# Cast copies at other steps of layer 0, and two gathers issued ahead of a weight slab

**Trace summary.** One profiled execution on the slowest core, in us unless ns is written; L12 is line 12 of the kernel. 1 busy time (PEld: TensorE's weight loads), 2 busy tenths in 40 slices (PEclk: granted clock), 3 DMA queues, 4 the chain that ended last, 5 costly groups with the idle time before them and its releaser, 6 DMA issues.

```text
span 2262.6 us, 56402 instructions; the slowest of 8 cores (2221.4 to 2262.6 us)
## 1 busy us (share of the span) xinstructions
PE 2051.1 (91%) x20842; PEld 1285.5 (57%) x20842; DVE 998.0 (44%) x2384; ACT 1458.3 (64%) x1561; POOL 702.9 (31%) x833
## 2 busy tenths in 40 slices
PE   3699999998899996678899989989999999999999
PEld 2244444444455543336566666666776667666667
DVE  4755555575122231884444344345333333333323
ACT  3434444431122222763898889889999999999983
POOL 3100000035345453313453353434213232222324
PEclk9899999999899998899999999999999999999999
DMA  9787888999797884873213322312253222322236
GB/s 214 198 158 159 166 151 153 131 139 247 243 298 250 260 232 168 261 245 103 64 38 101 90 65 74 111 55 76 72 140 93 57 82 62 95 67 76 58 117 202
DMA packets 141494, 315.22 MB, mean 139 GB/s; under 512 B 22614, under 2 KB 71766, under 8 KB 137260
## 3 DMA queue, kind: packets, MB, share of 16 engines
q0 software_dynamic: 34096, 127.25, 27.8%
q1 hardware_dynamic: 95756, 163.64, 23.1%
q10 hardware_dynamic: 11376, 20.71, 2.4%
HBM read 377.91 MB, written 117.18 MB: 219 GB/s over the span
## 4 chain that ended last, share of the span: by engine, by line
PE 77%; DVE 7%; DMA 5%; ACT 4%; issue 4%; DVEq 2%; another core or an unknown queue 1%; POOL 1%; ACTq 0%; SPq 0%; POOLq 0%
PE pbH L1511 12%; PE pbH L915 11%; PE pbH L1457 11%; PE pbH L1525 10%; PE pbH L1487 6%; PE pbH L1496 5%; PE pbH L523 4%; PE pbH L500 4%; PE pbH L443 3%; PE pbH L1483 3%; PE pbH L527 2%; PE pbH L900 1%; DMA wq_b<-wqT 1%; PE pbH L1461 1%; ACT sexp L1586 1%
## 5 line engine op out<-in xcount | busy, mean ns | idle before, releaser
L1586 ACT ACTIVATE sexp<-pbH,ebs 128x1024 bf16<-128x1024 f32 x1024 | 1069.6, 1115 | 96.5 <-PE pbH L1511 53.7
L1525 PE MATMUL pbH<-va,sexp 128*128 128x65 bf16 x8192 | 339.4, 194 | 26.8 <-DVE att L1666 17.6
L1511 PE MATMUL pbH<-qx,kx 64*128 64x512 bf16 x2048 | 321.3, 388 | 24.1 <-ACT sexp L1586 20.5
L1525 PEld LDWEIGHTS pbH<-va,sexp 128*128 128x128 bf16 x8192 | 318.1, 98 | 42.4 <-issue 32.2
L1457 PE MATMUL pbH<-xn,wqk_b 128*128 128x256 bf16 x2048 | 271.0, 276 | 2.9 <-SPq L275 2.2
L929 ACT CAST yb<-pbH 128x1024 bf16<-128x1024 f32 x79 | 79.9, 1012 | 287.2 <-PE pbH L915 164.6
L1457 PEld LDWEIGHTS pbH<-xn,wqk_b 128*128 128x128 bf16 x2048 | 184.5, 98 | 129.3 <-issue 108.5
L915 PE MATMUL pbH<-wsl,xgT 128*128 128x512 bf16 x1024 | 232.7, 381 | 3.7 <-DMA wsl<-wb,widx 3.0
L1331 POOL TENSOR_TENSOR sqs<-kx 128x256 bf16<-128x256 bf16 x128 | 78.5, 614 | 424.7 <-DVE kx L1605 418.1
L630 ACT ACTIVATE sg<-pbH 128x1024 bf16<-128x1024 f32 x64 | 65.5, 1024 | 169.7 <-PE pbH L500 169.7
L915 PEld LDWEIGHTS pbH<-wsl,xgT 128*128 128x128 bf16 x1024 | 97.9, 98 | 111.0 <-issue 5.9
(11 more groups left out here) (248 smaller groups left out, 2902.0 us busy)
## 6 DMA issues: line engine op xcount, KB each, us to landing
wb<-Wr POOLq DMA_DIRECT2D x16, 2048.0 KB, 23.7
yd<-yb ACTq DMA_DIRECT2D x79, 256.0 KB
xr<-x1f SPq DMA_DIRECT2D x64, 256.0 KB
out<-xo SPq DMA_DIRECT2D x64, 256.0 KB, 2.4
xn<-x SPq DMA_DIRECT2D x20, 512.0 KB, 5.5
x1d<-xn SPq DMA_DIRECT2D x20, 512.0 KB, 12.1
ohl<-wqkv SPq DMA_DIRECT2D x40, 256.0 KB
x1p<-x1d SPq DMA_DIRECT2D x18, 512.0 KB
```

The lines of the kernel that those rows point to most:

```text
L1511: m = e.matmul(out=K.pb[2 * (t % 3) + half][:], lhsT=K.kx[rows, u % 2, lay, jb * 128:(jb + 1) * 128], rhs=K.qx[rows, u % 2, lay, c * TC:(c ...
L1525: m = e.matmul(out=K.pb[6][:, i * 66:i * 66 + 65], lhsT=K.sexp[:, t % 4, half * 512 + i * 128:half * 512 + (i + 1) * 128], rhs=K.va[:, (u ...
L1586: e.activation(out=K.sexp[:, t % 4, :], in_=K.pbH[t % 3][:, 0:1024], func=AF.Exp, bias=K.ebs[:, u % 2, 4 * h + c:4 * h + c + 1]).then_inc( ...
```

**Old kernel.**

- time of three executions: 2258.85, 2259.26, 2491.97 us (median 2259.26)
- the profiled execution: its own time / span in the trace: 2264.2 us / 2262.6 us (core 0, the slowest)
- spans of the cores: 2221.4 to 2262.6 us
- PE busy: 2051.1 us, 91% of the span
- DVE / ACT / POOL busy: 44% / 64% / 31%
- PE MATMUL L443 (queries), x512: 119.8 us, 392 ns each
- PE MATMUL L915 (blocks), x1024: 232.7 us, 381 ns each
- DMA wb<-Wr L306, x16: 2048 KB each, 23.7 us from issue to landing

**Computes.**

```python
xn = _layernorm(x, axis=-1)
x = x + _L0_attn_ref(xn, ...) + _L0_ffn_ref(xn, ...)
# in _L0_ffn_ref:
s = jax.nn.softmax(raw_scores + expert_biases, axis=-1)
topk_vals, topk_idx = jax.lax.top_k(s, TOP_K)
xe = jnp.einsum('bsd,eod->bseo', u, Wr) + br
routed = jnp.einsum('bse,bseo->bso', g_topk, xe)
# then layer 1: layernorm, attention with 16 heads, and a ternary linear layer
```

**Change tried.** The list of (step, point) pairs for the 16 casts becomes 2, 3, 2, 3, 2, 3, 1 casts in steps 1 to 7; it was 2, 2, 2, 2, 2, 3, 3. Point 0 is the first query of the step, point 1 the third, point 2 the lengths after the queries. In the block stage, gathers 0 and 1 are issued ahead of the slab of turn 2, after the wait for `inv`, instead of behind it.

```diff
+CASTS = [(c_, w_) for c_, n_ in zip(range(1, 8), (2, 3, 2, 3, 2, 3, 1)) for w_ in ((0,), (0, 2), (0, 1, 2))[n_ - 1]]
...
     for x in range(NE):
-        ch, w = (x // 2 + 1, 2 * (x % 2)) if x < 10 else ((x + 8) // 3, (x + 8) % 3)
+        ch, w = CASTS[x]
         if w < 2:
             e.wait_ge(K.p_q, 4 * ch + 2 * w + 1)
         else:
...
     weights(K, e, 3, last)
-    e.wait_ge(K.p_oh, 1)
     for j in range(4):
         e.wait_ge(K.xn_st[j], 16 * NT // 4)
-    weights(K, e, 2, last)
     e.wait_ge(K.v_inv, 1)
     gather(K, e, 0)
     gather(K, e, 1)
+    e.wait_ge(K.p_oh, 1)
+    weights(K, e, 2, last)
     e.wait_ge(K.x1_st[1], 32 * had_in(1, NP, XP))
```

**Forecast.** TensorE was taken to set the pace in layer 0. From 2259 us, 42 us of stalls in steps 3 and 5 were added and 9 us gained at the hand-over: 2292 us, forecast as 2290, range 2251 to 2322.

**Outcome.** Slower: a run takes 2.8% more time than it did.

The kernel became slower. It takes 2324.11 us as a median (executions of 2319.66, 2323.95, 2324.28 and 2357.64). The ratio to the kernel before is 1.0281, 95% interval 1.0252 to 1.0311.

A forecast was written before the change was run, and what follows sets the result against it.

The forecast's parts named there:

- The direction: Whole kernel: slower, 2290 us predicted from a base of 2259; slower by over 2% was given 0.31, within 2% 0.67.
- the mechanism: Layer 0, steps 3 and 5: stores land and x loads run only after four casts end, stalling TensorE 42 us in all.
- 25 + 9 - 12.5 = 21 us: Layer 0, steps 3 and 5 each: TensorE's stall, from row end plus load and normalisation, minus when tiles are wanted.
- When the tiles are wanted: Layer 0, steps 3 and 5: TensorE wants the x tiles after two queries, 32 matmuls of 392 ns, 12.5 us in.
- When the row ends: Layer 0, steps 2 to 3: the fourth cast ends four times 21 us after step 2 began, some 25 us into step 3.
- From there to the transposes: Layer 0, after the row: 4.2 us for the load, an estimated 5 for statistics and normalisation, counted as 9.
- a store beside two casts: Layer 0, steps with two casts, before the change: a store to x1d was read as landing in 8.7 us.
- The gain: Hand-over to the blocks: an earlier slab and two gathers ahead of slab 2 save 9 of 13.2 us on the slowest core.
- The other side that I named: Layer 0: stores and loads slip between casts while TensorE has work, so only the gain stays: 2251 us; no separate chance.

**Why the prediction was wrong.**

The main cause of the outcome: the change makes each of two rows of casts four casts long without a gap, and the store of the old x tiles and the load of the next ones, which go one after the other, do not both land before such a row has ended. TensorE then stands 35.0 us in step 3 and 33.5 us in step 5 of layer 0 (68.5 us on the slowest core), and the kernel takes 2324 us, 1.0281 of the time before. With only the casts moved it took 2327 to 2335 us; with only the gathers moved, 2263 us beside 2266.

The prediction was 2290 us with a range of 2251 to 2322, so the time lies just outside. The direction was right, and so was the mechanism on the slowest core: two stalls, in steps 3 and 5, from stores that land only when the fourth cast has ended. The step that failed is the size of a stall, "25 + 9 - 12.5 = 21 us" (it comes to 21.5); 35.0 us were measured. All three of its terms were too favourable. Counted from the first matmul of step 3, at 220.16 us on core 1:

- When the tiles are wanted. I took two queries as 32 matmuls of 392 ns, 12.5 us. The 392 ns are how long one matmul takes, and matmuls overlap: in the chain of waits 16 of them take 3.45 us, 216 ns each, and all 32 took 7.07 us. TensorE wanted the tiles 7.1 us into the step. That is 5.4 us of the error. The Trainium skill, "TensorE: Matmul & The Clock Gate", section "Back-to-back issue gap", says that the spacing of matmuls is what matters for sustained throughput; it gives N / 2.4 + 2.5 ns for isolated warm ones, about 216 ns for 512 columns, and 131 ns as sustained in a real kernel. The stream here ran at 216 ns, the first figure and not the second.
- When the row ends. I put it 25 us into the next step. The step's first cast goes out when the first query is done, 4.1 us in, and took 26.4 us, so the row ended at 30.5 us. I had counted four times 21 us, about the shortest landing of a cast (20.8 us), without the time to that first query and without what the stores beside it take. That is 5.5 us.
- From there to the transposes. I counted 9 us for load and normalisation. The row ended at 250.7 us, the load was issued at 250.81 us, the statistics began at 256.85, the scalar engine's pass at 260.78 and the transposes at 262.27 us: 11.6 us. That is 2.6 us.

30.5 + 11.6 - 7.1 = 35.0 us, the wait that the profile shows.

One reading beneath the sum was wrong too, though it did not enter it. I read a store beside two casts as landing in 8.7 us. That is the median of the two stores whose landing the view gives (11.1 and 6.2 us), and neither is one that the first load of the step waits for. In step 5 of the kernel before, that load's first store went out at 368.08 us and the load itself at 391.79 us, 0.7 us after the end of the cast issued at 368.02 us (23.1 us to landing). So a single cast held the load back already, and the step had time for it: its tiles came before TensorE wanted them.

Two more kernels show that it is the row. With steps 3 and 5 freed of their first cast, and three casts still in steps 2 and 4, the stalls fell to 13.8 and 14.5 us and the time to 2288 to 2292 us. With one long row instead of two there was one stall, 32.0 us, and 2287 to 2292 us. The fourth cast holds up the load as well as the stores: a load that went at 229 us took 4.7 us where no fourth cast ran, and 21.4 us where one did.

The gain. I counted 9 of the 13.2 us that TensorE waited for the first gather on core 0. There, all of that wait went, and only 2.2 us for the vector engine were left. But the time is that of the slowest core. Core 0 ended 40.2 us later, core 1 71.8 us (2250.6 to 2322.4) and became the slowest; on core 1 that wait had been only 2.6 us, so there was nothing to give back. I had counted a gain of one core as a gain of the kernel. Nor is the account by core complete. Core 3, the slowest in two other executions, had waited 8.4 us for gathers before and none after, and still ended 69.1 us later; and of what core 0 did better than core 1, 14 us arose only behind the blocks (at the last block it was 54.2 us later than before, at the end 40.2). The cause of both stays open.

Much of what core 0 won at the hand-over comes from the casts, not from the order: the pool engine issued the first slab 12.5 us earlier in the last step. With only the casts moved core 0 waited for no gather; with only the order changed it waited 8.5 us, against 13.7 before, and the kernel's ratio was 0.9981 (0.995 to 1.0012).

The other side that I named, that stores and loads slip between casts and 2251 us result, did not come. On four cores (0, 2, 5 and 7) the stores did land before the fourth cast had ended, and the load went at 229 to 234 us, but it then took 19 to 21 us beside that cast, and TensorE still waited 32.1 to 32.8 us.

What stays open is why a store or a load is so slow beside casts. In 20 us of a row, on core 1, the casts' queue had 73 packets and 77.9% of the engines' time, the sync queue 311 packets and 7.9%. The Trainium skill, "DMA: Bandwidth & Descriptors", section "Queues, rings and completion order", says that each DMA engine goes round robin between the queues it has work for, a whole packet at a time. The counts fit in that both queues move side by side and a packet of a cast is long (3.4 us of an engine), but they are not one to one, and no kernel here had packets of another length: with the rows of the casts cut to a quarter of their length they stayed at 3.5 us, and the kernel at 2325 to 2327 us. So neither the length of a packet nor full engines or HBM, whatever the packets, is ruled out. Nor was a kernel tried in which the load waits for no store.

**What to carry to other kernels.**

Bulk copies with slack of their own are not free where they lie: ask which small transfers share the engines with them, and leave a gap in the row of copies before those must have landed, wide enough for all that go one after the other (here a store, then a load). Ask when the last copy on its way ends, not how many there are: a third copy in a step cost 14 us where the row then broke, and 35 us where the next step's first copy joined on. A median landing time hides this: look at the transfer that the next one waits for. For the time at which TensorE wants its data use the spacing of its matmuls in the chain, not the mean duration of one, and count a gain only on the core that sets the time afterwards.

**What the runs showed of the hardware.**

- Stores of 512 KB on the sync queue were held back by casts on their way, though each is an eighth of the bytes that a cast reads. Beside one cast (188.04 us, 23.2 us to landing) two stores issued from 187.75 us had landed by 211.92 us; with another cast going out before the first had ended, the two took 43.7 and 56.2 us (core 1), while on four other cores both had landed by 229 to 234 us, soon after it had gone out.
- A pair of loads took 4.7 us with no cast beside it and 21.4 us beside one that had been issued 7 us before.
- Cutting the casts' rows from 2048 to 512 numbers left their packets at about 24 KB and 3.5 us of an engine, and the first cast of step 3 at 24.4 to 27.7 us over the eight cores, where it had been 26.1 to 27.4.
- TensorE's granted clock, 1.00 in the 60 us of full work before, was 0.57 in the 40 us that hold the first stall and 0.97 in the 54 us after it (1.0 is the 2.4 GHz level, 0.5 the 1.2 GHz level), so a stall of 35 us costs little beyond itself: the first cast of step 3 and the next, 22.9 us apart on core 1 before, were 59.0 us apart, 36.1 more.
